# The six middle groups of attention written out on all five engines, in place of loops

### What is the reference?

```python
kc = k_cache[block_table].reshape(bsz, L, HK, D)          # L = 512
vc = v_cache[block_table].reshape(bsz, L, HK, D)
k_all = jnp.concatenate([kc, k], axis=1)                  # 544 keys
v_all = jnp.concatenate([vc, v], axis=1)
...
scores = jnp.einsum('bqhd,bkhd->bhqk', q, k_all) * SCALE
scores = jnp.where(valid[:, None, None, :], scores, -1e+30)
probs = jax.nn.softmax(scores, axis=-1)
o = jnp.einsum('bhqk,bkhd->bqhd', probs, v_all)
```

### Which lines change?

The loops over the middle groups become Python loops, so that each engine's code is written out for all groups. Every wait in attention is then on a constant, and every place is a constant too. GpSimd's gather takes its row numbers from the table directly, without copying the four columns of a sequence to a small tile first, and the copy's semaphore and tile go.

```diff
@@ SyncE
-            def load_sequence(b, j, after):
+            def load_sequence(b, slot, after):
                 pages = page_numbers(b)
                 sp.wait_ge(scores_done, after)
...
-            with sp.Fori(0, G - 1) as g:
-                for j in range(BG):
-                    load_sequence(g * BG + (j + 2), j, g * STEPS + (j + 1) * HK)
-            for j in range(BG - 2):
-                load_sequence((G - 1) * BG + j + 2, j, (G - 1) * STEPS + (j + 1) * HK)
+            for b in range(2, NB):
+                load_sequence(b, b % 2, (b - 1) * HK)
@@ GpSimd
-            def gather_values(b, slot, uses, used):
-
-                at = value_rows[:, b * LC:(b + 1) * LC] if isinstance(b, int) else value_rows[:, bass.ds(b * LC, LC)]
-                pool.wait_ge(pv_done, used)
-                pool.sem_inc(gather_turn, 1)
-                nc.gpsimd.tensor_copy(rows_now[:, slot * LC:(slot + 1) * LC], at).then_inc(rows_now_ready, 1)
-                pool.wait_ge(rows_now_ready, uses)
+            def gather_values(b, slot):
+
+                pool.wait_ge(pv_done, (b - 1) * HK)
                 pool.sem_inc(gather_turn, 1)
                 for c in range(LC):
                     nc.gpsimd.indirect_dma_start(
                         out=v_sb[slot][:, c, :], out_offset=None, in_=v_rows,
-                        in_offset=bass.IndirectOffsetOnAxis(ap=rows_now[:, slot * LC + c:slot * LC + c + 1], axis=0))\
+                        in_offset=bass.IndirectOffsetOnAxis(ap=value_rows[:, b * LC + c:b * LC + c + 1], axis=0))\
                         .then_inc(gathered_in[slot], DMA)
...
-            with pool.Fori(0, G - 1) as g:
-                for j in range(BG):
-                    gather_values(g * BG + (j + 2), j % 2, g * BG + (j + 1), g * STEPS + (j + 1) * HK)
-            for j in range(BG - 2):
-                gather_values((G - 1) * BG + j + 2, j, (G - 1) * BG + j + 1, (G - 1) * STEPS + (j + 1) * HK)
+            for b in range(2, NB):
+                gather_values(b, b % 2)
@@ ScalarE
-            with act.Fori(0, (G - 2) // 2) as h:
-                for s in (1, 0):
-                    attention_group(h * 2 + (2 - s), s)
+            for g in range(1, G - 1):
+                attention_group(g, g % 2)
@@ TensorE
-            with pe.Fori(1, G - 1) as g:
+            for g in range(1, G - 1):
                 attention_group(g)
@@ VectorE
-            with dve.Fori(0, (G - 2) // 2) as h:
-                for s in (1, 0):
-                    attention_group(h * 2 + (2 - s), s, (o_stored[s], h * DMA + DMA))
+            for g in range(1, G - 1):
+                attention_group(g, g % 2, (o_stored[g % 2], (g + 1) // 2 * DMA))
```

More of the change, by code:

```diff
@@ L129, in build @@
         value_rows = sb("value_rows", [P, NB * LC], U32)
-        rows_now = sb("rows_now", [P, 2 * LC], U32)
         small = sb("small", [P, 512])
@@ L284, in build @@
         scores_seen = sem("scores_seen")
-        pages_in, rows_made, value_rows_ready, rows_now_ready = map(sem, ("pages_in", "rows_made", "value_rows_ready", "rows_now_ready"))
+        pages_in, rows_made, value_rows_ready = map(sem, ("pages_in", "rows_made", "value_rows_ready"))
         gathered_in = [sem(f"gathered_in{s}") for s in range(2)]
@@ L449, in _ @@
                 sp.wait_ge(rstored[s], ROPE_BLK * G // 2 * DMA)
-            def load_sequence(b, j, after):
+            def load_sequence(b, slot, after):
                 pages = page_numbers(b)
                 sp.wait_ge(scores_done, after)
-                load_new(b, j % 2)
-                load_keys(j % 2, pages, 0, NPP)
+                load_new(b, slot)
+                load_keys(slot, pages, 0, NPP)
                 sp.wait_ge(pv_done, after)
-                load_new_values(b, j % 2)
-            with sp.Fori(0, G - 1) as g:
-                for j in range(BG):
-                    load_sequence(g * BG + (j + 2), j, g * STEPS + (j + 1) * HK)
-            for j in range(BG - 2):
-                load_sequence((G - 1) * BG + j + 2, j, (G - 1) * STEPS + (j + 1) * HK)
+                load_new_values(b, slot)
+            for b in range(2, NB):
+                load_sequence(b, b % 2, (b - 1) * HK)
             def load_head(h, s):
```

### Where does the old version spend its time?

One profiled execution on the slowest core, in us unless ns is written; L12 is line 12 of the kernel. 1 busy time (PEld: TensorE's weight loads), 2 busy tenths in 40 slices (PEclk: granted clock), 3 DMA queues, 4 the chain that ended last, 5 costly groups with the idle time before them and its releaser, 6 DMA issues.

```text
span 1656.7 us, 32336 instructions
## 1 busy us (share of the span) xinstructions
PE 1544.6 (93%) x8710; PEld 1248.1 (75%) x8711; DVE 1137.0 (69%) x2485; ACT 754.0 (46%) x2298; POOL 425.0 (26%) x471
## 2 busy tenths in 40 slices
PE   4999999978999999979999989999999999999998
PEld 3566666646777777768888878888788887878886
DVE  2667767776488888867777767777777767443354
ACT  2135656642456555544444444444444444323331
POOL 3012222226266666622221221222122211010000
PEclk9899999998999999989999999999999999999999
DMA  6324675337443456437877876787778786434421
GB/s 203 146 71 157 215 257 200 101 121 240 140 128 96 127 155 198 142 111 230 274 252 251 280 227 237 232 282 231 272 241 280 232 288 198 148 109 135 136 73 51
DMA packets 208829, 309.27 MB, mean 187 GB/s; under 512 B 19827, under 2 KB 159635, under 8 KB 204004
## 3 DMA queue, kind: packets, MB, share of 16 engines
q1 hardware_dynamic: 173284, 193.00, 36.7%
q0 software_dynamic: 24528, 84.78, 15.7%
q10 hardware_dynamic: 10928, 30.54, 4.7%
HBM read 249.79 MB, written 58.46 MB: 186 GB/s over the span
## 4 chain that ended last, share of the span: by engine, by line
PE 84%; issue 5%; DVE 4%; ACT 3%; DMA 2%; SPq 1%; POOL 1%; ACTq 0%; DVEq 0%; POOLq 0%
PE ps L1086 15%; PE ps L1068 7%; PE ps L1077 7%; PE ps L1069 7%; PE ps L915 5%; PE ps L1013 4%; PE ps L1015 4%; PE ps L1014 4%; PE ps L1122 4%; PE ps L1123 4%; PE ps L1124 4%; PE ps L1088 3%; PE ps L939 2%; PE ps L941 2%; PE ps L940 2%
## 5 line engine op out<-in xcount | busy, mean ns | idle before, releaser
L779 ACT ACTIVATE p_all<-p_all,negmax 128x544 f32<-128x544 f32 x256 | 191.7, 749 | 347.6 <-DVE negmax L1526 347.5
L1086 PEld LDWEIGHTS ps<-stage,cache 128*128 128x128 f32 x2048 | 251.2, 193 | 74.5 <-DVE stage L1543 27.6
L1086 PE MATMUL ps<-stage,cache 128*128 128x128 f32 x2048 | 278.7, 279 | 26.1 <-issue 15.9
L1526 DVE CUSTOM_DVE_ANT_0 p_all<-ps,mask_all 128x544 f32<-128x544 f32 x256 | 185.2, 723 | 29.2 <-DVE mask_all L1517 8.9
L1068 PE MATMUL ps<-cache,q_all 128*128 128x288 f32 x512 | 169.2, 412 | 0.7 <-ACT stage L745 0.7
L1013 PE MATMUL ps<-w_hi,x_hi 128*128 128x512 f32 x384 | 158.6, 413 | 6.1 <-DVE x_lo L1453 5.1
L1077 PE MATMUL ps<-ident,p_all 128*128 128x128 f32 x1024 | 154.7, 274 | 2.5 <-DVE p_all L1534 2.5
L1379 DVE TENSOR_TENSOR w_lo<-cache,w_hi 128x1024 fp32r<-128x1024 f32 x94 | 114.6, 1220 | 59.5 <-ACT w_hi L640 57.7
L1069 PE MATMUL ps<-cache,q_all 128*128 128x256 f32 x512 | 153.8, 382 | 0.0
L1543 DVE COPY stage<-ps 128x256 f32<-128x256 f32 x256 | 108.3, 423 | 66.1 <-PE ps L1078 58.1
L1015 PE MATMUL ps<-w_hi,x_lo 128*128 128x512 f32 x384 | 151.1, 393 | 0.0
(11 more groups left out here) (232 smaller groups left out, 3137.6 us busy)
## 6 DMA issues: line engine op xcount, KB each, us to landing
cache<-in_k_pages SPq DMA_DIRECT2D x512, 128.0 KB
cache<-in_experts SPq DMA_DIRECT2D x16, 1536.0 KB, 7.2
rope_dram<-stage SPq DMA_DIRECT2D x80, 256.0 KB, 2.5
q_all<-rope_dram SPq DMA_DIRECT2D x32, 512.0 KB
arena<-o_dram SPq DMA_DIRECT2D x30, 448.0 KB, 3.9
routed_dram<-arena ACTq DMA_DIRECT2D x47, 256.0 KB, 2.0
wstage<-in_wqkv SPq DMA_DIRECT2D x11, 1024.0 KB, 5.4
o_dram<-acc ACTq DMA_DIRECT2D x4, 2048.0 KB, 10.5
```

The costliest lines, as they stand in the source:

```text
L779: nc.scalar.activation(p_sb[n % RING][:, :], p_sb[n % RING][:, :], ACT.Exp, bias=negmax[:, n % RING:n % RING + 1], scale=-1.0, accum_out=r ...
L1086: mm(bank(6)[:, 0:P], v_sb[slot][:, c, hk * D:(hk + 1) * D], pt_sb[n % 2][:, c * P:(c + 1) * P], start=c == 0, stop=False)
L1526: nc.vector.tensor_tensor_reduce(out=p_sb[n % RING][:, :], in0=ps[n % 2][:, FIRST:FIRST + LK], in1=mask[slot][:, :], scale=1.0, scalar=3.0 ...
```

### How fast was the old version?

| what | value |
|---|---|
| median of 3 runs | 1,663.8 us (1,660.77 to 1,665.88) |
| profiled execution: its own time | 1,658.78 us |
| profiled execution: span | 1,656.7 us |
| instructions in the span | 32,336 |
| TensorE matmul busy | 1,544.6 us (93%) |
| VectorE busy | 1,137.0 us (69%) |
| ScalarE busy | 754.0 us (46%) |
| GpSimd busy | 425.0 us (26%) |
| chain that ended last | TensorE 84%, issue 5%, VectorE 4%, ScalarE 3% |
| instruction fetch in attention (719 to 1,425 us) | 58 packets, 0.59 MB |

### Did it help?

Change in run time: -0.87%.

| | before | after |
|---|---|---|
| median of 4 executions | 1,664.28 us | 1,649.91 us |
| lowest to highest | 1,660.77 to 1,665.88 us | 1,648.41 to 1,651.09 us |
| profiled execution: span | 1,656.7 us | 1,649.4 us |

The ratio is 0.9913, with a 95% interval of 0.9888 to 0.9938: the kernel became faster by 14.4 us, where 10.8 us were forecast from 1,663.8 us. The time lies in the stated range.

What follows compares the result with a forecast made beforehand. TensorE was taken to bound attention. Branches gone (6.7 and 2.9 us) and constants (3.4 us) sum to 13.0 us; less about 3 us for late fetches, the forecast was 1,653 us, from 1,643 to 1,667 us.

Steps and rivals of the forecast that it cites:

- TensorE bounds attention, and only what makes it wait counts: Attention, 719 to about 1,425 us: TensorE busy 58.8 of 60 us, so only its waits can be won.
- Two stretches of attention with fewer matmuls cost 6.7 and 2.9 us: At VectorE's two branches back: 380 and 407 matmuls instead of 428, costing 6.7 and 2.9 us.
- Written out, the branches are gone: Foot of VectorE's attention loop: 4.25 and 3.32 us before its next instruction vanish, winning 6.7 and 2.9 us.
- the sum: Attention: the branch gains of 6.7 and 2.9 us and 3.4 us from constants, 13.0 us together.
- Constants in place of registers bring 3.4 us over 24 sequences: Looped groups: a sequence takes 21.35 us with constants instead of 21.49 us, 3.4 us over 24.
- GpSimd's copy and SyncE's registers bring nothing: Off the path in attention: no wait of TensorE ends on gathers or key loads, so no gain.
- About 3 us taken off for late fetches of straight code: Attention: five engines fetch new code beside busy transfers; about 3 us deducted for occasional late fetches.
- the prediction's two terms: Attention: branches gone, 6.7 and 2.9 us, and constants for registers, 3.4 us; together 13.0 us.
- The rival, late fetches of straight code near 1,675 us: Six middle groups: late fetches stop VectorE or ScalarE 3 to 4 us, once or more each; chance of slower 0.16.

### Why was the prediction right, and what it had wrong?

The change made the kernel faster by 14.4 us (1,664.3 to 1,649.9 us, ratio 0.9913, 0.9888 to 0.9938), against 1,653 us forecast. The forecast gain of 10.8 us lies inside that interval, which runs from some 10 to 19 us.

The main cause is that two engines, VectorE and ScalarE, each had one long loop body of two groups, and stood without instructions for 3.4 to 4.3 us whenever they branched back, twice in attention. With those two loops alone written out the kernel took 1,649.7 us, the whole gain; with everything written out but those two it took 1,661.3 us, 1.8 us under the kernel before.

**TensorE bounds attention, and only what makes it wait counts: right.** Attention shortened by 13.9 us, from 702.9 to 689.0 us between its first and last step.

**Two stretches of attention with fewer matmuls cost 6.7 and 2.9 us: right in size.** Groups 3 and 5, at whose start the two engines branch back, took 6.6 and 3.1 us more than their neighbours before, the first including a stretch at half clock behind an idle TensorE. After the change they hold no such wait. The "about 5 us" that TensorE was said to have stood idle before the clock fell were 3.7 us: the chain leaves TensorE earlier, while it still has work.

**"Written out, the branches are gone", read as VectorE's branch alone: this step was wrong, and the sum hid it.** The prediction followed the chain of waits, which names the last of two late halves. ScalarE branched back in the same places and stood still for 2.8 us by itself in the first. With VectorE's loop alone written out the kernel took 1,656.8 us, and its trace has TensorE waiting 3.7 us for ScalarE instead. With ScalarE's loop alone written out the ratio was 1.0000 (0.9983 to 1.0017), and TensorE waited for VectorE as before. With both it was 0.9922, and neither place held a wait. The sum held since the change writes out both; for an edit of VectorE alone the same sum would have been too large.

**Constants in place of registers bring 3.4 us over 24 sequences: nearly right.** A looped group without a branch back took 85.9 us and a written one 85.4 us, so 0.5 us a group and 3.0 us over six. Some 0.09 us of each sequence is at the step in which VectorE makes the mask: 0.41 us of wait for TensorE became 0.32 us. A version with VectorE in short loops on registers lost 0.5 to 1.0 us a group again and still had a median of 1,649.1 us, so a few microseconds of that kind are at the edge of what the times can tell.

**GpSimd's copy and SyncE's registers bring nothing: right as far as measured.** Together with TensorE's loop they are the 1.8 us above, and attention's groups without a branch took as long without them as with them.

**About 3 us taken off for late fetches of straight code: the size fits the trace by luck.** Packets of instructions in attention rose from 58 to 88, and the middle groups show no new wait of TensorE for a fetch. The six groups became 10.2 us shorter instead of the 13.0 us of the prediction's two terms, for another reason: TensorE waited twice for keys, 1.3 and 1.2 us. The prediction had found no such wait in the kernel before. The last keys of the first of these sequences landed 13.95 us after their issue had ended and 23.4 us after it had begun, where a sequence takes 21.4 us. Three other versions with SyncE's code written out had no wait for keys in their traces, and neither had the one with only VectorE's and ScalarE's loops written out, whose six groups were 12.5 us shorter; why the keys were late in those two places was not tried. What brings the gain from 10.2 to 13.9 us is luck as well: the first and the last group took 1.5 and 2.2 us less in this execution, and they differ as much among runs with the same code.

**The rival, late fetches of straight code near 1,675 us, did not come.** One trace shows something like it: with VectorE's and ScalarE's loops put back into the changed kernel, VectorE stood for 2.4 us in straight code a step behind its branch, and TensorE waited 1.8 us for it.

What made just these branches dear is the length of the body. In the kernel before, VectorE's and ScalarE's branches over bodies of 609 and 397 recorded instructions took 3.4 to 4.3 us to the next round, and those over at most 253 took 0.15 to 0.36 us. With VectorE's body cut to 170 records, on registers and with six branches back, each took 0.30 to 0.33 us, no instructions were fetched behind the one looked at, and the kernel was as fast as written out. For ScalarE the length rests on the comparison alone, as its loop was not run in shorter rounds. That the time goes into a fetch is read from the traces: in the kernel before, two packets of instructions were moved while the two engines stood still, and each engine went on 1.2 to 1.5 us after the end of one. A branch that isn't taken had its next instruction 0.06 to 0.09 us later, in the version with loops of one round.

The Trainium skill (Runtime: NRT & Kernel Launch, section Instruction fetch mechanics) states that an engine's instruction memory holds 512 instructions, TensorE's 2,048, filled in order, and that a taken branch whose target isn't held "forces a DMA fetch of the target page before execution can continue". The trace agrees in kind: VectorE's 609 records dear, its 170 cheap, and TensorE's round of 1,297 records (608 of them matmuls) cheap at 0.26 to 0.39 us. No run shows where the limit lies: ScalarE's 397 records were dear and SyncE's 370 cheap at 0.24 to 0.26 us, and a body length in between was not tried on either.

### What carries over to other kernels?

Look at the foot of every loop for time from its branch to the engine's next instruction, on all engines whose results meet in one wait, and not only on the one that the chain names: two that stand still at the same time hide each other, and mending one may bring half (0.9947 for VectorE's loop) or nothing (1.0000 for ScalarE's) of what both bring (0.9922). A long loop body is what is dear, not the loop: writing it out, or cutting VectorE's body in shorter rounds with all else written out, gave the same time here (1,649.9 and 1,649.1 us). When an engine has one long body, its number of rounds tells at once how often the price is paid.

### What did the runs show of the hardware that was not expected?

- The price of a taken branch jumps: 0.15 to 0.36 us for the rounds of VectorE's and ScalarE's loops of at most 253 recorded instructions, and 3.39 to 4.32 us for those of 397 and 609.
- TensorE branched back over 1,297 recorded instructions, 608 of them matmuls, in 0.26 to 0.39 us, with its weight loads going on 0.11 us apart.
- An idle stretch of TensorE of 2.9 to 3.7 us was followed by half clock at six of the eight places in the four kernels with a long loop body: the eight value products took up to 2.05 us instead of 0.89 to 1.13 us, and of the 6.6 us that group 3 lost in the kernel before, TensorE's wait itself was 3.7 us. It did not come each time: behind a wait of 2.8 us in the kernel before, and of 3.1 us with VectorE's and ScalarE's loops put back into the changed kernel, the granted clock stayed at 1.00.
